# A transformer sandwich on one core: the first pair's projections made inside layer one, scatters in three groups, and another end of the attention call

## Chip, core and metric

The kernel runs on one core of one Trainium2 chip. The metric is the device time of one execution in microseconds (us). Engines are called as the profile calls them: PE is TensorE (PEld its weight loads), DVE is VectorE, ACT is ScalarE, POOL is GpSimd, and SP is SyncE, which here only issues transfers.

## Reference

The input is 4 sequences of 512 tokens of 256 features, in float32. Layer one is a linear attention with rotary embedding; layer two is ordinary causal attention with 32 query heads and 8 key/value heads of 64 features, and then a mixture of 8 experts of which each token takes two. Both layers sit in a residual with layer norms.

```python
def _L0_attn_ref(X, W_in, b_in, W_out, b_out):
    QKV = jnp.einsum('bsd,ed->bse', X, W_in) + b_in
    Q, K, V = jnp.split(QKV, 3, axis=-1)
    Q = rope(Q, rot_dim); K = rope(K, rot_dim)
    A = jnp.sum(feature_map(K) * V, axis=-2)
    Y = A[:, None, :] * Q
    return jnp.einsum('bsd,ed->bse', Y, W_out) + b_out + X

def attention(h, wq, wk, wv, wo):
    q = (h @ wq)...; k = (h @ wk)...; v = (h @ wv)...      # 32 heads of q, 8 of k and v
    scores = jnp.einsum('bhqd,bhkd->bhqk', q, k) / jnp.sqrt(jnp.float32(D))
    scores = jnp.where(causal, scores, jnp.finfo(scores.dtype).min)
    attn = jax.nn.softmax(scores, axis=-1)
    out = jnp.einsum('bhqk,bhkd->bhqd', attn, v)
    return out.transpose(0, 2, 1, 3).reshape(b, s, NH * D) @ wo

x = x + _layernorm(_L0_attn_ref(_layernorm(x), ...))
x = x + _layernorm(_L0_ffn_ref(_layernorm(x), ...))   # h = x + attention(rmsnorm(x)); h + moe(rmsnorm(h))
```

In `moe` the router's softmax over 8 experts picks two for a token, and `relu(t @ w1) * (t @ w3) @ w2` of each is added with its weight.

## The kernel before

The program is a chain of blocks with a barrier between them: `layer_one`, `attention`, `route`, `experts`, `combine`. In each block every engine has its own instruction list, written out by hand, and the lists meet only at semaphores. Nothing of a block starts before all engines have left the block ahead of it.

`layer_one` goes over 4 sequences b. Its last steps for a sequence are, in order: the second layer norm's root (`deviation("x1", b)`, ACT), scale and offset (`scale_x1`, DVE), `make_zn` and `make_z` (ACT, four instructions each), the transposes `turn_zn` (PE), and the normed input of layer two as a high and a low float32r part, `high_hT` (ACT) and `low_hT` (DVE). `keep["hT"]` holds both parts.

`attention` goes over 16 pairs t (sequence b = t // 4, pair k = t % 4 of two key/value heads). A pair has 8 units: par 0 or 1 for the two key/value heads, times 4 blocks of 128 queries u with 4, 3, 2, 1 blocks of keys. `AGENDA` is the order of steps in a unit, for PE, ACT and DVE alike:

- `score h` gives two matmuls of the next unit (L986, L987), then DVE takes the row's maximum against the causal mask (`largest`, L1337) and ACT the exponential (`exponential`, L1138). DVE waits for the mask and for `wo` at the start of the block (`consts_loaded`, 32), and PE does after its first four scores.
- `turn` transposes probabilities (L1051), `mix` multiplies them with v (L1061) and ACT takes the result to `outT` (L1180).
- `proj` makes a projection of the coming pair (L973, six float32r matmuls in three passes), which ACT takes to k_raw, q_raw or vT; POOL splits k and q into high and low parts (`split_k`, `split_q`) and the weights too (`split_weights`). Only the pair at hand and the next are held.
- `invert` and `inverse` turn the softmax sums into a transposed `inverseT`. SP stores it to DRAM and loads it again, spread over the partitions, as `scales` (`spread`); POOL multiplies `outT` by it into `scaledT` (`scale`, L1262). `rows u` multiplies the previous pair's `scaledT` by `wo` (L995), and DVE adds that to z.

The first pair has no pair ahead of it, so its five projections k, qa0, qb0, v, turnv and their splits stand at the start of the block. After the last pair PE makes the four `rows` of that pair, transposes z and makes the router's logits, and DVE goes through the routing (`soften`, `choose`, `place`).

From the second sequence on the previous sequence is routed meanwhile. POOL writes each token's row to its two experts' slots by indirect DMA: `scatter(b, c)` issues 4 of them and waits until they have landed. `scatter(b, 0)` stands in pair k = 3, `scatter(b, 1)` in pair k = 0 of the next sequence, each between the weights' splits and `split_k(t, 0)`; the last sequence's first two groups are both in the last pair. POOL's list in a pair is: `split_k(t,1)`, `split_q(t,1,0)`, `scale(t-1,1)`, `split_q(t,1,1)`, the splits of wkv and wq0, a scatter if there is one, `split_k(t,0)`, `split_q(t,0,0)`, `split_q(t,0,1)`, the split of wq1, `scale(t,0)`.

## Time and profile before

| | |
|---|---|
| median of 3 runs | 1405.38 us (1404.77 to 1405.68) |
| the profiled execution's own time | 1407.04 us |
| its span in the trace | 1405.2 us |
| layer one ends, attention's first instruction | 108.92 us, 109.43 us |
| attention's first maximum (DVE) | 128.21 us |
| router's logits of the last sequence taken | 917.73 us |
| PE busy over the span | 90% |

Times in the trace count from the start of the span. The table's places are starts of instructions, except for the end of layer one, which is the end of its last one. A window's row gives each engine's busy time in it and the clock that TensorE was granted as a share of 2.4 GHz: 1.00 is 2.4 GHz and 0.50 is 1.2 GHz.

### The profile page before, as it was taken

The page shows a single profiled execution, that of the slowest core. Times are in us where ns is not written, and L with a number is a line of the kernel's source. Part 1 is how long each engine was busy: PE and PEld are TensorE (multiplying, and loading weights), DVE is VectorE, ACT ScalarE, POOL GpSimd, SP SyncE. Part 2 cuts the span into 40 slices and gives each one's busy share as a digit, 9 for nine tenths or more (in the row PEclk, how much of TensorE's full clock was granted, in tenths as well). Part 3 has the DMA queues.
Part 4 walks back from the last instruction along what each step waited for, and adds up shares of the span by engine and source line. Part 5 has one row for each costly group of instructions (what it writes and reads, how often), then busy time and mean ns, then how long its engine had stood idle before and what let it go on. Part 6 is the DMA issues. An engine that isn't in the chain of part 4 may idle for free. (4 is left out here: it accounts for less than half of the span.)

```text
span 1405.2 us, 26302 instructions
## 1 busy us (share of the span) xinstructions
PE 1265.5 (90%) x8588; PEld 1047.0 (75%) x8588; DVE 863.1 (61%) x2347; ACT 841.8 (60%) x2157; POOL 696.3 (50%) x710
## 2 busy tenths in 40 slices
PE   6965999999999999999998999718999999999990
PEld 3643777777777777777776777518999999999990
DVE  4672555555567655577554586347777777777753
ACT  4563666666665665656665666316666666677653
POOL 4626777767766686776777667221222211212210
PEclk9987999999999999999999999958999999999995
DMA  9933111111111202111111110146766666666624
GB/s 271 270 94 115 33 52 32 46 42 44 39 54 35 66 24 61 39 46 47 47 54 39 42 44 21 56 136 218 210 209 206 207 203 200 201 201 202 208 46 127
DMA packets 131874, 150.52 MB, mean 107 GB/s; under 512 B 8256, under 2 KB 118208, under 8 KB 131776
## 3 DMA queue, kind: packets, MB, share of 16 engines
q1 hardware_dynamic: 123616, 139.05, 32.1%
q0 software_dynamic: 8160, 10.26, 4.2%
q8 instruction: 49, 0.80, 0.2%
q14 instruction: 49, 0.40, 0.1%
HBM read 117.14 MB, written 32.15 MB: 106 GB/s over the span
## 5 line engine op out<-in xcount | busy, mean ns | idle before, releaser
L1138 ACT ACTIVATE probs<-ps,shift 128x256 f32<-128x256 f32 (+3 forms) x512 | 267.0, 528 | 166.1 <-DVE shift L1337 160.5
L1337 DVE CUSTOM_DVE_ANT_0 ps<-ps,causal 128x256 f32<-128x256 f32 (+3 forms) x512 | 244.0, 511 | 192.0 <-PE ps L987 183.3
L1756 PE MATMUL ps<-rowsT_high,w_high 128*128 128x256 f32 x736 | 211.1, 287 | 2.3 <-DVE rowsT_low L1891 1.8
L1864 POOL DMA_INDIRECT sum_rows<-result,token x46 | 71.9, 1563 | 282.4 <-ACT result L1821 275.4
L1756 PE MATMUL ps<-rowsT_high,w_low 128*128 128x256 f32 x736 | 208.2, 283 | 0.0
L1756 PE MATMUL ps<-rowsT_low,w_high 128*128 128x256 f32 x736 | 208.0, 283 | 0.0
L986 PE MATMUL ps<-k_high,q_parts 128*128 128x256 f32 (+3 forms) x512 | 182.7, 370 | 13.4 <-issue 9.9
L1884 DVE TENSOR_TENSOR w_low<-w_raw,w_high 128x512 fp32r<-128x512 f32 x276 | 180.7, 684 | 14.0 <-ACT w_high L1799 14.0
L1051 PE MATMUL ps<-ident,probs 128*128 128x128 f32 x1280 | 183.1, 277 | 3.3 <-DVE probsT L1492 2.5
L1799 ACT CAST w_high<-w_raw 128x512 fp32r<-128x512 f32 x276 | 160.3, 616 | 25.2 <-PEq L1547 23.1
L1061 PE MATMUL ps<-probsT,v 128*64 128x256 f32 x1280 | 167.7, 390 | 2.6 <-DVE probsT L1492 2.2
L1051 PEld LDWEIGHTS ps<-ident,probs 128*128 128x128 f32 x1280 | 143.9, 141 | 32.7 <-issue 18.8
L987 PE MATMUL ps<-k_low,q_parts 128*128 128x256 f32 (+3 forms) x512 | 158.7, 323 | 0.0
L1756 PEld LDWEIGHTS ps<-rowsT_high,w_high 128*128 128x128 f32 x736 | 139.1, 189 | 2.9 <-DVE rowsT_low L1891 2.2
L1756 PEld LDWEIGHTS ps<-rowsT_high,w_low 128*128 128x128 f32 x736 | 140.0, 190 | 0.0
L1756 PEld LDWEIGHTS ps<-rowsT_low,w_high 128*128 128x128 f32 x736 | 139.9, 190 | 0.0
L1492 DVE COPY probsT<-ps 128x512 f32<-128x512 f32 x160 | 110.0, 687 | 47.8 <-PE ps L1051 47.4
L1061 PEld LDWEIGHTS ps<-probsT,v 128*64 128x64 f32 x1280 | 79.7, 136 | 75.7 <-issue 32.4
L995 PE MATMUL ps<-wo,scaledT 128*128 128x256 f32 x512 | 125.5, 390 | 7.2 <-POOL scaledT L1262 6.5
L986 PEld LDWEIGHTS ps<-k_high,q_parts 128*128 128x128 f32 x512 | 97.3, 190 | 44.4 <-issue 35.3
L1899 DVE TENSOR_TENSOR product<-relu,ps 128x512 f32<-128x512 f32 x92 | 62.6, 681 | 95.5 <-ACT relu L1810 95.5
L995 PEld LDWEIGHTS ps<-wo,scaledT 128*128 128x128 f32 x512 | 98.1, 195 | 22.0 <-issue 7.6
(201 smaller groups left out, 2733.4 us busy)
## 6 DMA issues: line engine op xcount, KB each, us to landing
w_raw<-in_w SPq DMA_DIRECT2D x69, 1024.0 KB, 5.0
slot_rows<-zeros SPq DMA_DIRECT2D x10, 1677.0 KB, 20.5
scales<-row_scales SPq DMA_DIRECT2D x128, 128.0 KB, 3.2
wq_raw<-in_wq SPq DMA_DIRECT2D x32, 256.0 KB, 2.8
rows<-slot_rows SPq DMA_DIRECT2D x23, 258.0 KB, 4.8
wkv_raw<-in_wkv SPq DMA_DIRECT2D x16, 256.0 KB, 2.8
x<-in_x SPq DMA_DIRECT2D x4, 512.0 KB, 6.0
wo<-in_wo SPq DMA_DIRECT2D x1, 2048.0 KB, 11.1
```

The costliest lines, as they stand in the source:

```text
L986: pe.matmul(ps[:, SCORES + h, 0:n], q_parts[:, par, h, at], k_high[:, par, 0:n], start=True, stop=False)
L987: pe.matmul(ps[:, SCORES + h, 0:n], q_parts[:, par, h, at], k_low[:, par, 0:n], start=False, stop=True).then_inc(scores_in_psum, 1)
L995: last = pe.matmul(ps[:, bank, 0:D], scaledT[:, x // 2, x % 2, u * P:(u + 1) * P], wo[:, bass.ds((t - 1) % PAIRS * 4 + x, 1), :].rearrange ...
L1051: last = pe.transpose(ps[:, TURN + n % 2, h * P:(h + 1) * P], probs[:, u % 2, h, j * P:(j + 1) * P], ident[:])
L1061: last = pe.matmul(ps[a * HD:(a + 1) * HD, MIX, 0:2 * P].rearrange("p (m q) -> p m q", q=P), v[:, j, par * HD:(par + 1) * HD], heads[:, a] ...
L1138: act.activation(probs[:, u % 2, h, 0:n], ps[:, SCORES + h, 0:n], ACT.Exp, bias=shift[:, u % 2, h:h + 1], scale=-1.0, accum_out=total[:, p ...
L1337: dve.tensor_tensor_reduce(bank, bank, causal[:, S - n:S], -float(HD) ** -0.5, -NEG, ALU.add, ALU.min, shift[:, u % 2, h:h + 1]).then_inc( ...
L1492: dve.tensor_copy(probsT[:, (n + 2 * par) % 4, :], ps[:, TURN, :]).then_inc(turned_taken[0], 1)
L1756: last = pe.matmul(ps[:, UP + m % 4, at:at + BLK], parts[x][a][:, par, c, m * P:(m + 1) * P], rowsT[b][:, par, c * BLK:(c + 1) * BLK], sta ...
L1799: act.copy(parts[x][0][:, par, i, k], raw[x][:, i, k]).then_inc(high_ready[x], 1)
L1864: pool.indirect_dma_start(dram["sum_rows"], bass.IndirectOffsetOnAxis(token[:, par, h:h + 1], 0), result[:, par, h, :], None, compute_op=A ...
L1884: dve.tensor_tensor(parts[x][1][:, par, i, k], raw[x][:, i, k], parts[x][0][:, par, i, k].bitcast(F32), ALU.subtract)\
```

## The change

Three edits in one.

1. The first pair. While layer one still runs, SP loads the first pair's wkv and wq0 behind the zero fills, into the tile `t_rows`, which is free then. POOL splits them after its last layer-one work. PE makes `project_first` k and qa after the last `make_y`, qb and v after `turn_zn(2)`, and the transposes of v after `turn_zn(3)`. ACT takes k, qa and the transposed v, DVE takes qb and v, and POOL splits k, qa and qb. The parts live in tensors that both blocks share. The attention block then begins with its first scores; of the weights only wq1 is loaded there ahead of the mask and `wo`. To make room, the tile `square` is halved, with a wait of ACT on its own earlier square.
2. The scatters. The eight indirect DMAs of a sequence go in groups of 3, 3 and 2, in pairs k = 3, k = 0 and k = 1; `set_tokens` moves from the start of pair k = 1 to just ahead of the first group. The last sequence's groups are all three in the last pair.
3. The end. In the last unit `rows 3` comes first. The last pair's second `scale` has no DRAM trip: a constant `spreader` lets PE spread `inverseT` over the partitions in 8 matmuls into PSUM (`spread_inverse`), and DVE multiplies from there (`scale_last`). The four last `rows` are made in two halves, `half_rows(u, 0)` from the first scaled tile and `half_rows(u, 1)` from the second.

```diff
@@ layer_one, SP, behind the zero fills
+            for name, source in (("wkv", "wkv"), ("wq0", "wq")):
+                sp.dma_start(first_raw[name], dram[source][0:1].rearrange("o (c p) n -> (o p) c n", p=P)).then_inc(first_loaded, 16)
...
@@ layer_one, PE
             make_y(3, 1)
+            project_first("k")
+            project_first("qa")
             pe.wait_ge(hT_done, 2)
             turn_zn(2)
+            project_first("qb")
+            project_first("v")
             pe.wait_ge(hT_done, 3)
             turn_zn(3)
+            turn_first_v()
@@ layer_one, ACT
             deviation("x1", 2)
+            take_first("k", 0, first["k_raw"][:])
             deviation("y", 3)
             make_zn(2)
+            take_first("qa", 1, q_raw[:, 0, :])
             make_z(2)
             high_hT(2)
             deviation("x1", 3)
             make_zn(3)
             make_z(3)
             high_hT(3)
+            take_first("turnv", 4, first["v"][:].rearrange("p t d -> p (t d)"))
@@ layer_one, DVE
             scale_x1(3)
+            dve.wait_ge(first_in_psum, 3)
+            dve.tensor_copy(q_raw[:, 1, :], ps[:, FIRST_BANK["qb"], :]).then_inc(first_taken["qb"], 1)
+            dve.wait_ge(first_in_psum, 4)
...
+            dve.tensor_copy(q0[:], ps[:, FIRST_BANK["v"], :]).then_inc(first_taken["v"], 1)
             low_hT(3)
@@ attention
+        LAST_UNIT = ["rows 3", "invert 1", "turn 0", "inverse 1", "mix 0"]
...
-            for x in WEIGHTS:
-                load(x, 0)
+            load("wq1", 0)
             sp.dma_start(causal[:], dram["causal"]).then_inc(consts_loaded, 16)
             sp.dma_start(wo[:], dram["wo"].rearrange("(k p) n -> p k n", p=P)).then_inc(consts_loaded, 16)
...
+            def half_rows(u, par):
+
+                for m in range(2):
+                    last = pe.matmul(ps[:, SCORES + u, 0:D], scaledT[:, par, m, u * P:(u + 1) * P],
+                                     wo[:, (PAIRS - 1) * 4 + 2 * par + m, :], start=(par + m == 0), stop=(par + m == 2))
...
+                for m in range(2):
+                    for u in range(UNITS):
+                        n = (2 * u + m) * 2
+                        last = pe.matmul(ps[:, TURN + m, u * P:(u + 1) * P], spreader[:, n:n + 2, :].rearrange("k a p -> k (a p)"), inverseT[:],
+                                         start=True, stop=True)
...
+            spread_inverse()
             pe.wait_ge(exp_done, 32 * ALL)
-            pe.wait_ge(inverse_taken, 2 * ALL)
-            pe.wait_ge(rows_added, (ALL - 1) * UNITS)
+            pe.wait_ge(scaled[0], ALL)
+            for u in range(UNITS):
+                half_rows(u, 0)
+            pe.wait_ge(scaled[1], ALL)
             pe.wait_ge(gate_scaled, 2)
-            rows(ALL, 0, SCORES + 0)
-            rows(ALL, 1, SCORES + 1)
+            half_rows(0, 1)
+            half_rows(1, 1)
             turn_z(0)
-            rows(ALL, 2, SCORES + 2)
+            half_rows(2, 1)
             turn_z(1)
             make_logits(0)
-            rows(ALL, 3, SCORES + 3)
+            half_rows(3, 1)
...
@@ attention, POOL
+            GROUPS = (0, 3, 6, TS * TOPK)
...
                     if routes(b) and k == 3:
+                        set_tokens(b)
                         scatter(b, 0)
-                    if k == 0 and b > 1:
-                        scatter(b - 1, 1)
+                    if k < 2 and b > 1:
+                        scatter(b - 1, k + 1)
...
                 else:
-                    scatter(b, 0)
-                    scatter(b, 1)
+                    set_tokens(b)
+                    for g in range(3):
+                        scatter(b, g)
...
@@ attention, DVE
+                dve.tensor_tensor(scaledT[:, 1], outT[:, 1], ps[:, TURN:TURN + 2, :], ALU.mult).then_inc(scaled[1], 1)
```

## Rows read from the trace of the kernel before

**Rows 1.** The page, first part: busy time, share and instructions.

```profile
PE 1265.5 (90%) x8588; PEld 1047.0 (75%) x8588; DVE 863.1 (61%) x2347; ACT 841.8 (60%) x2157; POOL 696.3 (50%) x710
```

**Rows 2.** Timeline, the start of attention: start us, duration us, engine, line, operation.

```profile
111.39 0.44 SPq L911 DMA_DIRECT2D wo<-in_wo  x1
...
128.21 0.70 DVE L1337 CUSTOM_DVE_ANT_0 ps<-ps,causal 128x512 f32<-128x512 f32 x1 [19.28 <-PE ps L987]
...
131.71 0.60 PE L986 MATMUL ps<-k_high,q_parts 128*128 128x512 f32 x1 [3.35 <-POOL q_parts L1251]
...
134.57 0.69 ACT L1138 ACTIVATE probs<-ps,shift 128x512 f32<-128x512 f32 x1
```

**Rows 3.** Timeline, the tail of layer one.

```profile
94.89 1.66 DVE L592 SCALAR_TENSOR_TENSOR x<-x,y_rstd 128x256 f32<-128x256 f32 x4
...
96.64 2.06 ACT L361 ACTIVATE z<-x,x_offset,x_rstd 128x256 f32<-128x256 f32 x4
...
107.51 1.41 DVE L606 SCALAR_TENSOR_TENSOR hT_low<-ps,ln,hT_high 128x512 fp32r<-128x512 f32 x2 [5.53 <-ACT hT_high L368]
```

**Rows 4.** Windows: engines' busy time, granted clock, DMA share, GB/s.

```profile
118.20:122.60 4.40, 3.73 (x10) 2.50 (x11) 0.00 (x0) 0.59 (x1) 3.74 (x4) 0.61 0.94 300
124.00:125.80 1.80, 1.65 (x6) 1.05 (x6) 0.00 (x0) 0.06 (x2) 1.44 (x3) 1.00 0.00 0
```

**Rows 5.** Timeline, the same DVE line an earlier time, and POOL beside it.

```profile
85.34 2.68 DVE L592 SCALAR_TENSOR_TENSOR x<-x,y_rstd 128x256 f32<-128x256 f32 x4
85.48 1.47 POOL L490 TENSOR_TENSOR qT<-q,qsw 128x512 f32<-128x512 f32 x1
```

**Rows 6.** The loads of `wo`: issue with KB and us to landing; the window's DMA.

```profile
wo<-in_wo SPq DMA_DIRECT2D x1, 2048.0 KB, 11.1
...
110.80:120.60 9.80, 5.42 (x12) 3.66 (x12) 0.00 (x0) 0.59 (x1) 5.78 (x7) 0.50 1.00 317
```

**Rows 7.** Timeline, POOL's scatter in pair 8, and what follows scatters in pairs 8, 9.

```profile
536.22 0.97 POOL L1279 DMA_INDIRECT slot_rows<-t_rows,slots  x1 [0.30 <-issue]
540.51 0.60 POOL L1234 CAST k_high<-k_raw 64x512 fp32r<-64x512 f32 x1 [3.32 <-DMA slot_rows<-t_rows,slots]
...
561.70 0.20 POOL L1270 COPY t_rows<-token_ids 128x8 f32<-128x8 f32 x1 [0.26 <-POOL scaledT L1262]
...
588.63 0.60 POOL L1234 CAST k_high<-k_raw 64x512 fp32r<-64x512 f32 x1 [5.71 <-ACT k_raw L1123]
```

**Rows 8.** Timeline, PE's third score after the scatters of pairs 7, 8, 12.

```profile
504.77 0.47 PE L986 MATMUL ps<-k_high,q_parts 128*128 128x512 f32 x1 [1.62 <-issue]
...
553.99 0.47 PE L986 MATMUL ps<-k_high,q_parts 128*128 128x512 f32 x1 [2.82 <-issue]
...
754.11 0.47 PE L986 MATMUL ps<-k_high,q_parts 128*128 128x512 f32 x1 [2.81 <-issue]
```

**Rows 9.** Window behind the wait at 553.99, columns as in rows 4.

```profile
555.00:558.70 3.70, 3.70 (x11) 2.47 (x11) 1.49 (x5) 1.45 (x4) 1.25 (x1) 0.54 0.23 73
```

**Rows 10.** Timeline, pair 9: POOL's last q split and PE's third score.

```profile
600.75 1.29 POOL L1251 TENSOR_TENSOR q_parts<-q_raw,q_parts 64x512 fp32r<-64x512 f32 x1 [0.18 <-POOL q_parts L1249]
...
605.06 0.39 PE L986 MATMUL ps<-k_high,q_parts 128*128 128x512 f32 x1
```

**Rows 11.** Timeline, the last pair and the end of attention.

```profile
884.84 0.96 POOL L1279 DMA_INDIRECT slot_rows<-t_rows,slots  x1 [4.64 <-DMA slot_rows<-t_rows,slots]
...
894.47 0.66 PE L1051 MATMUL ps<-ident,probs 128*128 128x128 f32 x4
...
902.57 2.34 POOL L1262 TENSOR_TENSOR scaledT<-outT,scales 128x1024 f32<-128x1024 f32 x1 [1.97 <-DMA scales<-row_scales]
...
905.05 6.20 PE L995 MATMUL ps<-wo,scaledT 128*128 128x256 f32 x16 [6.51 <-POOL scaledT L1262]
...
913.62 1.97 PE L995 MATMUL ps<-wo,scaledT 128*128 128x256 f32 x8
...
917.73 0.19 DVE L1538 COPY logits<-ps 128x32 f32<-128x32 f32 x1 [1.22 <-PE ps L1038]
```

More of the change, by code:

```diff
@@ L233, in turn_zn, with project_first, turn_first_v @@
                 last.then_inc(znT_in_psum, 1)
+            def project_first(name):
+                x = "wkv" if name in ("k", "v") else "wq0"
+                part = {"k": 0, "v": 1, "qa": 0, "qb": 1}[name]
+                pe.wait_ge(first[f"{x}_split"], 1)
+                pe.wait_ge(hT_done, 1)
+                pe.wait_ge(kv_taken, B * TS)
+                pe.wait_ge(q_taken, B * (DC + 1))
+                for c in range(DC):
+                    for i, j in PASSES:
+                        last = pe.matmul(ps[:, FIRST_BANK[name], :], first["parts"][x][i][:, c, part * P:(part + 1) * P],
+                                         keep["hT"][j][:, c, 0:S], start=((c, i, j) == (0, 0, 0)), stop=((c, i, j) == (DC - 1, *PASSES[-1])))
+                last.then_inc(first_in_psum, 1)
+            def turn_first_v():
+                pe.wait_ge(first_taken["v"], 1)
+                pe.wait_ge(first_taken["k"], 1)
+                for t in range(TS):
+                    last = pe.transpose(ps[:, FIRST_BANK["turnv"], t * P:(t + 1) * P], q0[:, t * P:(t + 1) * P], ident[:])
+                last.then_inc(first_in_psum, 1)
             pe.wait_ge(ident_loaded, 16)
@@ L760, in attention @@
         w_loaded = {x: sem(f"{x}_loaded") for x in WEIGHTS}
-        w_split = {x: sem(f"{x}_split") for x in WEIGHTS}
+        w_split = dict(wkv=first["wkv_split"], wq0=first["wq0_split"], wq1=sem("wq1_split"))
         proj_in_psum = sem("proj_in_psum")
@@ L853, in steps @@
         def steps(t, o):
-            for what, which in (step.split() for step in AGENDA[o]):
-                if skipped(t, (what, which)) or what == "score" and is_last(t) and o == 7:
+            for what, which in (step.split() for step in (LAST_UNIT if is_last(t) and o == 7 else AGENDA[o])):
+                if skipped(t, (what, which)):
                     continue
@@ L936, in free_bank @@
             def free_bank(t, use):
-                before = [u for u in USES[:USES.index(use)] if not skipped(t, u)]
+                uses = LAST_USES if is_last(t) else USES
+                before = [u for u in uses[:uses.index(use)] if not skipped(t, u)]
                 if not before:
@@ L1183, in unit @@
                         take_zT(b, j)
-            for name in ("k", "qa0", "qb0", "v", "turnv"):
-                take(-1, name)
             for h in range(GR):
```

153 lines of the change are left out of this document (105 added, 48 removed).

## The prediction

> **What bounds the kernel.** I read the page first: PE is busy for 90% of the span [rows 1], so time can only come from places where PE waits, and the change touches three of them. Then I read the timeline at each place, and windows for TensorE's clock. A count of PE's waits over 0.35 us in attention shows a steady stretch of pairs with none, and the waits that there are lie at the block's start, behind the scatters and at the block's end.
>
> At the start, DVE's first maximum stands at 128.21, and PE's third score waits another 3.35 us for POOL's second q split [rows 2]; the fourth exponential starts at 134.57. The last instruction of layer one ends at 107.51 + 1.41 = 108.92 [rows 3]. So 25.6 us pass in which PE does little but the first pair's projections.
>
> Behind scatters, PE's third score of the coming pair shows waits of 1.62, 2.82 and 2.81 us in pairs 7, 8 and 12 [rows 8]; pair 11 is like pair 7. They are put down to "issue", but POOL's last q split ends 0.1 us before the matmul each time, so it is the split that is late, and it is late because it stands behind four scatters and their landing.
>
> At the end, PE's row work waits until 905.05 for a POOL multiplication that waits for the DRAM trip of the softmax scales, and then runs at a mixed clock, 6.20 us for the first two `rows` against 1.97 us for one later [rows 11].
>
> **Start.** Removed from the block: five projections, their evictions, two weight splits and three k and q splits. What does not move is `wo`: DVE's first maximum waits for it, and in the kernel before that wait is covered by the projections. Now it is uncovered, and sets the start.
>
> First layer one's end. A projection is six matmuls, 1.65 us at the full clock [rows 4], or 3.3 at half. PE has no work from about 91.4 to 96.9, and the two it gets there fit. ACT's copy of qa comes between `make_zn(2)` and `make_z(2)` at 96.64 [rows 3], where ACT has work without a gap until `high_hT(2)`, on which the rest hangs: +0.6, the 0.59 of a copy (ACT in the first row of the windows) [rows 4]. The other copies fall into gaps: k's before ACT needs `y`'s moments, qb's and v's while DVE waits 5.53 us for `hT_high` [rows 3], turnv's beside DVE's last `low_hT`. The projections of qb and v must end before `turn_zn(3)` can start about 105: from 99 on they take 3.3 to 6.6 us, so even at half clock they just fit. A gain is possible as well: if they keep the clock up, `turn_zn(3)` takes less. POOL's splits of k take 4.4 us [rows 4]; three such from 94 on end near 108, before the block does. I take +0.5, bounds -0.5 and +2: layer one ends at 109.4.
>
> One of DVE's instructions pays for POOL's new work. L592 takes 1.66 us for four with POOL idle [rows 3] and 2.68 with POOL's qT beside it [rows 5], so the last `add_x` may cost 1.0 more. ACT, busy with `high_hT(2)` until then, hides about all of it. The Trainium skill, "SBUF — State Buffer", section "Who interferes with whom", has this as a rule: a DVE instruction with two SBUF inputs and a GpSimd one that reads SBUF share a read port, and the second to issue waits. The two rows agree; by the rule alone, with nothing hiding it, the layer's end would be 1.0 later and the forecast 1386.
>
> Then `wo`. It was issued 111.39 - 108.92 = 2.47 us after the layer's end [rows 2]; two issues of about 0.44 each ahead of it are gone, so now at 109.4 + 1.6 = 111.0. It landed 11.1 us after issue, while the queue moved 317 GB/s [rows 6]. Ahead of it are now 0.5 MB less, 0.52/317 = 1.65 us: 9.45 us, landing at 120.5. Against that, the next pair's wkv and wq0 are issued right behind it instead of some 3 to 5 us later, since their splits are done; if they share fully, 1.65 us are lost again, 122.2. I take 121.3. DVE's four maxima follow each other by 0.7 or less [rows 2], so the fourth exponential starts at about 124.2 instead of 134.57: 10.4 us gained.
>
> PE has then idled since its first four scores and restarts at 1.2 GHz, as in the kernel before at 131.71, where a score took 0.60 against 0.47 later [rows 2, 8]; the half clock of rows 9 lasted over 3 us. That stretch now falls where PE is the bound: 3 us at half speed lose 1.5. Start: -10.4 + 1.5 = -8.9, bounds -7 and -11.
>
> **Scatters.** One indirect DMA costs POOL 0.97 + 0.30 = 1.27 us, and from the last one's start to the next instruction it is 4.3 [rows 7]. Groups of three take one off in pairs 7, 8, 11 and 12. In pairs 7 and 11 `set_tokens` comes in, 0.20 + 0.19 of wait = 0.4 [rows 7]. PE's waits there are longer than 1.27 apart from that, so they shrink one for one: 2 x 0.9 + 2 x 1.27 = 4.3 us. After the 2.82 us wait in pair 8 TensorE fell to a mean of 0.54 for 3.7 us [rows 9], which cost 3.7 x 0.46 = 1.7 us; behind the 1.62 us of pair 7 no window shows less than 1.00. With 1.55 left of the wait in pair 8, I count the 1.7 as saved. Middle: -6.0. Bounds: 0 for the clock and a third DMA that lands as late as the fourth did, -1; and -7.5.
>
> The third group goes into pairs 9 and 13. `split_k` there waits 5.71 us for k anyway [rows 7]. Two DMAs need 0.9 + 1.27 + 4.3 to 5.3 = 6.5 to 7.5 us, so the splits come 0.8 to 1.8 later. The last of them ended at 602.04 against PE's use at 605.06 [rows 10]: 3.0 of slack, cost 0, and if the landing takes 3 us more, about 1.5 per pair.
>
> **End.** PE starts the last unit's transposes at 894.47 [rows 11]. Now `rows 3` comes first, 1.97: 896.5. Then DVE's addition and reciprocal, the transposition, ACT's copy, `mix` and its eviction: `outT` complete near 898.8. The spreading is 8 matmuls of 128 columns; four transposes of that width took 0.66, so 1.3, or 2.5 if each is two passes as in L995: 1.8, done by 900.3. The first halves are two `rows` in size, 3.9. They need POOL's `scale(15, 0)`: with three waits instead of two POOL's last scatter lands near 898 (second group from 884, third from 892, by 4.64 + 0.96 behind each group's last [rows 11]), plus 2.34: 900.7. So the halves run 900.7 to 904.6, and DVE's multiplication (1024 columns: four DVE instructions of 256 took 1.66 [rows 3], POOL's took 2.34) is hidden behind them. After that four second halves of 0.98, with two transposes of z and one pair of logits between them, 1.4: 909.9. From the end of the last `rows`, 913.62 + 1.97, to DVE's logits at 917.73 it is 2.1 us, as before: 912.0. End: -5.7, bounds -4 (the clock falls in the gaps) and -7.
>
> What follows, routing and experts, has the same instructions in the same order.
>
> **Sum.** -8.9 - 6.0 - 5.7 = -20.6. The profiled execution took 1407.04 with a span of 1405.2; the median of the runs is 1405.38. The terms are differences, so the span should be 1384.6, and against the median I predict 1385.0.
>
> **Rivals.**
> - *The constants lag further.* The next pair's three weight loads (0.79 MB) all go through beside `wo`: 2.5 us later. For it: nothing holds them back now. Against: they stand behind it in one queue. 1387.5. Chance 0.13.
> - *The landing sets the scatter's wait, not the number.* Then the middle gives 1 to 2 us and the clock still falls in pair 8: 1389. For it: landings vary, 3.32 against 4.64 of wait [rows 7, 11]. Against: the issues are 1.27 apart whatever the landing. 0.10.
> - *The third group stalls pairs 9 and 13*, 1.5 each or more: 1388. Against: the slack of 3.0. 0.05.
> - *Layer one grows by 2 us or more*, through the shared port or late weights behind the zero fills, so that the move only changes where PE waits: 1387. 0.07.
> - *More than forecast.* PE's clock is up sooner, `turn_zn(3)` is faster, the halves start earlier: 1380 or less. 0.04.
> - *Slower than before.* PE restarts at 1.2 GHz at about 122 into steps that hand over between engines, and does not come up. PE-bound work at half clock takes double, so the gain of 20.6 is gone once it stays down for 41 us of running time, to about 163, and all of the first two pairs would give about +20: 1425. For it: PE has never been idle for about 10 us ahead of pair 0. Against: PE stayed low for only 3.7 us in pair 8, with the same kind of steps [rows 9]. 0.02.
>
> **Numbers.** The forecast, with all three parts paying, has 0.59, and its own range is 1381.5 to 1388. The range for 8 in 10 runs from 1380.5 to 1391, which takes in the lagging constants, the landing rival and most of the port's. 0.2% or 2.8 us is about what this measurement can tell from no change. Faster 0.97, same 0.01, slower 0.02.
>
> **What would show it.** `wo`'s landing and DVE's first maximum within 0.3 us of each other near 121; layer one's end at 109 to 110; PE's third-score waits at 0.7, 1.5, 0.7 and 1.5 us with no window under 1.00 in pair 8; none in pairs 9 and 13; the logits taken 5 to 6 us sooner after the last unit's start, at 17.5 us behind it, and no `scales` load after it. The prediction is wrong if the first maximum comes before 119 or after 123, if POOL's q splits still end as late, or if PE's clock stays at half through the first pair.

## The result, and the profile after

The changed kernel takes 1385.2 us (median, 1383.1 to 1390.9) where the kernel before took 1405.5 beside it: a ratio of 0.985, 95% interval 0.983 to 0.9875. The forecast was 1385.0. Its profiled execution took 1386.14 with a span of 1384.3, 20.9 less than the span before. The total is right; two of the three terms under it are not, and they miss in opposite directions.

To see that, three moments are read off the timeline of each kernel: DVE's copy of pair 0's first softmax inverse, which ends the start; the same copy of pair 15, which ends the middle; and DVE's `logits` copy, which ends attention. From `slots` to the end of the span it is 477.0 us before and 477.6 after, which is why the three stretches below add up to 21.4 us and the span lost 20.9.

| us | before | after | measured | forecast |
|---|---|---|---|---|
| start, to the first inverse of pair 0 | 150.85 | 144.15 | -6.70 | -8.9 |
| middle, from there to that of pair 15 | 724.68 | 715.69 | -8.99 | -6.0 |
| end, from there to the logits | 42.20 | 36.48 | -5.72 | -5.7 |

**Layer one's tail.** Timeline of the kernel after, DVE and POOL, in its last 25 us; it answers to [rows 3, 5].

```profile
84.85 4.06 DVE L665 SCALAR_TENSOR_TENSOR x<-x,y_rstd 128x256 f32<-128x256 f32 x4
86.52 0.69 POOL L570 CAST wkv_high<-t_rows 128x512 fp32r<-128x512 f32 x1
87.29 1.33 POOL L571 TENSOR_TENSOR wkv_low<-t_rows,wkv_high 128x512 fp32r<-128x512 f32 x1
...
97.69 0.56 ACT L415 COPY t_rows<-ps 128x512 f32<-128x512 f32 x1
...
108.50 1.41 DVE L679 SCALAR_TENSOR_TENSOR hT_low<-ps,ln,hT_high 128x512 fp32r<-128x512 f32 x2 [3.39 <-ACT hT_high L409]
```

`add_x(2)` takes 4.06 us instead of the 2.68 of [rows 5], with POOL's weight splits beside it, and ACT's copy of qa its 0.56. The layer ends at 109.91, 1.0 later than before, where 0.5 was forecast. But `add_x(2)` itself starts 0.5 us sooner in this execution (84.85 against 85.34). From its start to the layer's end it is 25.06 us instead of 23.58, so the change costs the layer 1.5 us.

**The start of attention.** SP, DVE, ACT and PE, then the load of `wo` (KB, us from issue to landing); answers to [rows 2, 6].

```profile
111.36 0.43 SPq L993 DMA_DIRECT2D wo<-in_wo  x1
...
123.30 0.70 DVE L1437 CUSTOM_DVE_ANT_0 ps<-ps,causal 128x512 f32<-128x512 f32 x1 [13.39 <-DMA wo<-in_wo]
...
125.02 0.66 PE L1069 MATMUL ps<-k_high,q_parts 128*128 128x384 f32 x1 [10.88 <-ACT probs L1240]
...
126.10 0.69 ACT L1240 ACTIVATE probs<-ps,shift 128x512 f32<-128x512 f32 x1
```

```profile
wo<-in_wo SPq DMA_DIRECT2D x1, 2048.0 KB, 11.7
```

`wo` is issued 0.36 us later than forecast, at 111.36, and lands not 9.45 but 11.7 us after its issue, at about 123.1; DVE's first maximum goes 0.2 behind it, at 123.30 for a forecast of 121.3. The releaser is the one forecast: `wo` sets the start. The fourth exponential starts 8.5 us sooner, not 10.4. Then PE runs at 1.2 GHz, as the windows say (from:to, length, busy time of PE, PEld, DVE, ACT and POOL, granted clock, DMA share, GB/s):

```profile
124.00:130.00 6.00, 4.79 (x16) 4.09 (x17) 4.21 (x14) 4.25 (x12) 0.00 (x0) 0.50 0.04 8
130.00:132.00 2.00, 2.00 (x11) 1.64 (x11) 0.36 (x2) 1.45 (x5) 0.00 (x0) 0.79 0.00 0
132.00:134.00 2.00, 2.00 (x19) 1.39 (x18) 1.32 (x3) 1.14 (x3) 1.28 (x3) 1.00 0.00 0
```

**Scatters.** The waits of PE from 480 to 780 us, by what ended them (us in total, times, longest). First the kernel before, then the one after:

```profile
PE ps L986 <- issue: 9.9, 5, 2.8
```

```profile
PE ps L1069 <- issue: 2.6, 4, 1.0
```

One of the five is a wait that the prediction doesn't list. It stands in pair 12, at an earlier score than that of [rows 8]:

```profile
749.59 0.47 PE L986 MATMUL ps<-k_high,q_parts 128*128 128x512 f32 x1 [1.05 <-issue]
```

So 7.3 us of waits are gone in the scatter pairs. With the 1.7 us of the clock behind pair 8, which is at 1.00 there now, that is the 9.0 of the middle. The single waits after are 1.04, 0.32, 0.91 and 0.36 us in pairs 7, 8, 11 and 12; 0.7, 1.5, 0.7 and 1.5 had been forecast. It is pairs 8 and 12 that gained too much, and POOL's and SP's timeline in pair 8 says where, against [rows 7]:

```profile
527.50 0.97 POOL L1385 DMA_INDIRECT slot_rows<-t_rows,slots  x1 [0.30 <-issue]
530.55 0.60 POOL L1336 CAST k_high<-k_raw 64x512 fp32r<-64x512 f32 x1 [2.08 <-DMA slot_rows<-t_rows,slots]
...
528.72 2.56 SPq L976 DMA_DIRECT2D scales<-row_scales  x4
```

From the start of the last indirect DMA to POOL's `k_high` it is 3.05 us, not the 4.29 of before. In pair 9 the third group costs nothing: POOL still waits for k, as the forecast had it.

```profile
577.11 0.61 POOL L1336 CAST k_high<-k_raw 64x512 fp32r<-64x512 f32 x1 [3.25 <-ACT k_raw L1225]
```

**The end**, PE and POOL, answering to [rows 11]:

```profile
878.77 1.99 PE L1078 MATMUL ps<-wo,scaledT 128*128 128x256 f32 x8
...
881.07 2.34 POOL L1364 TENSOR_TENSOR scaledT<-outT,scales 128x1024 f32<-128x1024 f32 x1 [6.45 <-PE ps L1078]
...
882.47 2.05 PE L1100 MATMUL ps<-inverseT,spreader 16*128 16x128 f32 x16
884.44 7.13 PE L1086 MATMUL ps<-wo,scaledT 128*128 128x256 f32 x24
...
896.32 0.19 DVE L1646 COPY logits<-ps 128x32 f32<-128x32 f32 x1 [1.21 <-PE ps L1142]
```

The logits come 17.55 us after the last unit's first instruction; 17.5 was forecast. POOL waits for `rows 3` to have used `scaledT`, not for the last scatter.

### The profile page after: what moved, and what is told of

Read it like the earlier page. It is cut to its first block and busy times, and to the rows that moved or that the text cites. A ratio compares the mean times of both kernels' runs of the same rounds, so it can differ in the third digit from the quotient of the medians.

```text
span 1384.3 us, 26325 instructions
## 1 busy us (share of the span) xinstructions
PE 1264.2 (91%) x8604; PEld 1049.2 (76%) x8604; DVE 866.7 (63%) x2350; ACT 840.0 (61%) x2155; POOL 694.9 (50%) x710
## 5 line engine op out<-in xcount | busy, mean ns | idle before, releaser
L1078 PE MATMUL ps<-wo,scaledT 128*128 128x256 f32 x480 | 113.9, 380 | 0.0
L1880 PE MATMUL ps<-w_high,gatedT_high 128*128 128x256 f32 x368 | 105.0, 285 | 3.4 <-DVE gatedT_low L2013 1.0
## 6 DMA issues: line engine op xcount, KB each, us to landing
slot_rows<-zeros SPq DMA_DIRECT2D x10, 1677.0 KB, 19.8
wo<-in_wo SPq DMA_DIRECT2D x1, 2048.0 KB, 11.7
```

Of the source, the lines that this page charges most:

```text
L1078: last = pe.matmul(ps[:, PROJ, 0:D], scaledT[:, x // 2, x % 2, u * P:(u + 1) * P], wo[:, bass.ds((t - 1) % PAIRS * 4 + x, 1), :].rearrange ...
L1880: last = pe.matmul(ps[:, DOWN + h, 0:D], gatedT[a][:, m, h * P:(h + 1) * P], parts["w2"][b][:, par, m, :], start=((m, a, b) == (0, 0, 0)), ...
```

## The experiments

All have the same landmarks, from their profiled executions. "Start", "middle" and "end" are the stretches of the table above. Every ratio below is against runs of the kernel before made beside it; their medians lie between 1405.5 and 1407.0.

| kernel | layer one ends | first maximum | start | middle | end | span | median of its runs |
|---|---|---|---|---|---|---|---|
| before | 108.92 | 128.21 | 150.85 | 724.68 | 42.20 | 1405.2 | 1405.5 |
| changed | 109.91 | 123.30 | 144.15 | 715.69 | 36.48 | 1384.3 | 1385.2 |
| changed, again | 109.46 | 120.46 | 140.54 | 715.38 | 36.48 | 1379.9 | 1383.2 |
| start alone | 109.29 | 121.16 | 141.00 | 723.41 | 41.64 | 1393.4 | 1395.3 |
| old scatter | 109.83 | 121.94 | 141.74 | 723.27 | 34.79 | 1387.6 | 1394.5 |
| old end | 111.02 | 122.75 | 143.18 | 714.97 | 41.09 | 1386.5 | 1389.6 |
| groups alone | 109.26 | 130.64 | 150.54 | 714.66 | 42.47 | 1395.1 | 1397.5 |
| mask alone | 110.12 | 114.61 | 134.86 | 720.07 | 34.79 | 1377.5 | 1378.8 |
| loads held | 109.54 | 122.20 | 143.13 | 715.94 | 36.48 | 1383.7 | 1385.6 (one run) |
| PE kept busy | 110.93 | 123.40 | 142.47 | 723.66 | 38.12 | 1392.1 | 1394.0 (one run) |
| groups 2, 3, 3 | 110.76 | 123.90 | 145.16 | 713.89 | 38.11 | 1384.5 | 1382.7 |
| POOL's work alone | 109.84 | 132.30 | 151.87 | 725.97 | 42.09 | 1407.4 | 1409.3 (one run) |
| scales held | 109.35 | 131.58 | 150.98 | 716.47 | 41.50 | 1396.0 | 1397.8 |
| mask and 2, 3, 3 | 110.26 | 114.81 | 135.30 | 715.81 | 36.48 | 1375.1 | 1376.8 |

### The parts, one by one

The changed kernel with the scatter of before:

```diff
-            GROUPS = (0, 3, 6, TS * TOPK)
-            def scatter(b, g):
+            def scatter(b, c):
...
-                    if k < 2 and b > 1:
-                        scatter(b - 1, k + 1)
+                    if k == 0 and b > 1:
+                        scatter(b - 1, 1)
```

> The changed kernel with the scatters in two groups of four again. The two traces put 9.0 us of the gain between pair 7 and pair 13. If the groups alone made that, this kernel takes about 1394 (9 more than the changed one), pairs 7, 8, 11 and 12 lose 0.5, 4.2, 1.0 and 3.5 again, and TensorE falls to half clock once behind pair 8. If it is worth what the prediction summed, 6.0, it takes 1391. If the middle moved because all stands at other times than before, and not for the groups, it stays near 1386.

Measured: 1394.5 us, ratio to the kernel before 0.9925 (0.9905 to 0.994). The middle is 723.27, within 1.5 of the kernel before, and PE's waits are back at 1.63, 2.79, 1.70 and 2.73 us. So the middle's gain goes when the groups go. (The profiled execution is the fastest of the four, 1389.4: 7.6 us of middle are lost in it, and its start and end are 2.4 and 1.7 us shorter than in the changed kernel's first profile.) What differs from the kernel before is where TensorE's clock fell: behind the wait in pair 12 and not behind that in pair 8, and not in the end stage either, where both the changed kernel's profiles show a fall. The end is 1.69 us shorter for it: the 24 matmuls of `half_rows` take 5.45 us here and 7.13 in the changed kernel. Windows of this kernel, the second of them in pair 12 and the last over the end stage:

```profile
544.00:546.00 2.00, 1.39 (x6) 1.22 (x7) 0.50 (x1) 0.00 (x0) 1.53 (x3) 1.00 0.00 0
...
742.00:744.00 2.00, 2.00 (x5) 1.55 (x6) 0.78 (x3) 0.08 (x1) 1.82 (x2) 0.50 0.00 0
...
884.00:900.00 16.00, 15.21 (x91) 12.85 (x89) 5.66 (x15) 2.88 (x8) 2.54 (x2) 1.00 0.01 2
```

and of the changed kernel's end stage:

```profile
884.00:886.00 2.00, 2.00 (x10) 1.66 (x9) 1.22 (x1) 0.00 (x0) 0.00 (x0) 0.79 0.00 0
886.00:888.00 2.00, 2.00 (x6) 1.56 (x5) 0.00 (x0) 0.00 (x0) 0.00 (x0) 0.50 0.00 0
888.00:890.00 2.00, 2.00 (x9) 1.67 (x9) 0.00 (x0) 0.00 (x0) 0.00 (x0) 0.85 0.00 0
```

The changed kernel with the end of before:

```diff
-        LAST_UNIT = ["rows 3", "invert 1", "turn 0", "inverse 1", "mix 0"]
+        LAST_UNIT = [s for s in AGENDA[7] if not s.startswith("score")]
...
-            spread_inverse()
...
-            half_rows(0, 1)
-            half_rows(1, 1)
+            rows(ALL, 0, SCORES + 0)
+            rows(ALL, 1, SCORES + 1)
```

> The changed kernel with the old last unit, the DRAM trip of the last scales, POOL's second multiplication and whole rows. By the prediction and by both traces 5.7 us are lost: about 1391. The logits are then taken 23.3 us behind the last unit's first PE instruction instead of 17.5. Rival: part of the gain comes from POOL's multiplication having moved ahead, which the third group would undo; then under 5.

Measured: 1389.6 us, ratio 0.989 (0.987 to 0.991). The end is 41.09 instead of 36.48, so the new end with one clock fall in it is worth 4.6 us here. That is under 5, as the rival had it, but not for the rival's reason: POOL's multiplication starts 3.8 us behind the last unit's first instruction, as in the kernel before. The logits come 22.2 us behind the last unit's first instruction instead of 23.3, and the first two `rows` take 5.09 us where they took 6.20 in [rows 11]. The old end spreads with the clock, from 41.09 to 42.47 in the six kernels that have it, and the new one from 34.79 without a fall to 38.12. The most that the new end gave is 7.4 (34.79 against 42.20).

The kernel before with the three groups and nothing else:

```diff
+            GROUPS = (0, 3, 6, TS * TOPK)
+            def scatter(b, g):
...
-                    if k == 0 and b > 1:
-                        scatter(b - 1, 1)
+                    if k < 2 and b > 1:
+                        scatter(b - 1, k + 1)
```

> The kernel before with the groups of 3, 3 and 2 alone. If groups are worth 9.0 wherever the stage stands: 1396.5. By the prediction's sum: 1399.4. The difference between this and the first of these runs tells whether the parts add up. In pairs 9 and 13 no wait of PE over 0.5 us is expected from either.

Measured: 1397.5 us, ratio 0.994 (0.992 to 0.996). The middle is 714.66, 10.0 less than before, with no window under 1.00 in pairs 8 and 12. With the start of before, the groups alone thus give more than the 6.0 that the prediction had for them.

The changed kernel with the scatter and the end of before, so that only the start is left:

```diff
-            GROUPS = (0, 3, 6, TS * TOPK)
-            def scatter(b, g):
+            def scatter(b, c):
...
-            half_rows(0, 1)
+            rows(ALL, 0, SCORES + 0)
```

> The changed kernel with the old scatter in two groups of four and the old end, so that only the first pair's projections and parts in layer one are left of the change. Theory (the three parts add): the start is worth 6.7 us in the profile (first inverse of pair 0 at 144.15 against 150.85), so 1405.4 - 6.7 = 1398.7 us, between 1397 and 1400.5, with TensorE's four waits at the third score back at about 1.6, 2.8, 1.7 and 2.8 us, and from the second inverse of pair 15 to the logits 21 to 22 us. As forecast before the result the start was worth 8.9: 1396.5. Rival: part of the start's gain is given back or multiplied in the scatter pairs because the DMAs then meet SP's loads at another time; then it is over 1402 or under 1396.

Measured: 1395.3 us, ratio 0.992 (0.990 to 0.995), below the interval that I had set from the one profile after. The first maximum comes at 121.16 and the start ends at 141.00, 9.9 us earlier than before, so here the start is worth more than in the changed kernel's own profile, and more than the 8.9 of the prediction. The rival's "under 1396" came true, but not in the scatter pairs, as the rival had it: the middle is 723.41. The start is the same code in both. Therefore the changed kernel was run again:

> The changed kernel once more, unaltered, for the spread: the same landmarks within 0.5 us of each other would say that the profile shown is typical; where the clock of TensorE falls in another place (pair 8, pair 12 or the end stage) the stretch that has it is 1.5 to 2 us longer. Expected 1383 to 1387 us, with the fall in one of these places. If wo lands other than 11.7 us after its issue, the first inverse of pair 0 moves by as much.

Measured: 1383.2 us, ratio 0.983 (0.980 to 0.986). Middle and end are within 0.3 us of the first profile. The start is 3.6 us shorter. Of that, 2.4 come from `wo`, which lands 9.3 us after its issue instead of 11.7, 0.45 from layer one's end, and 0.8 from the stretch behind the first maximum (20.08 us instead of 20.85):

```profile
120.46 0.70 DVE L1437 CUSTOM_DVE_ANT_0 ps<-ps,causal 128x512 f32<-128x512 f32 x1 [11.00 <-DMA wo<-in_wo]
```

```profile
wo<-in_wo SPq DMA_DIRECT2D x1, 2048.0 KB, 9.3
```

Over the seven profiles whose start is the changed kernel's (two of the changed kernel; old scatter, old end, loads held, groups 2, 3, 3, start alone) the start ends between 140.5 and 145.2, mean 142.7, and `wo` takes 9.3 to 11.7 us. Against 150.5 to 151.0 in the three without any of it (before, groups alone, scales held) that is -8.1 on average, from -5.6 to -10.3.

Three things spread in these starts. Layer one reaches `add_x(2)` anywhere from 84.2 to 85.9 us; the difference is there before 53 us and is not the change's. The landing of `wo` spreads by 2.4 us. And the half clock behind the first maximum lasts longer in some than in others, which is priced below. The landing holds a surprise besides: it takes 10.6 us on average in the seven, and 10.4 to 11.1, on average 10.7, in the four kernels with the start of before (before, groups alone, scales held, POOL's work alone), in which 0.5 MB more stands ahead of it.

### What stands behind the start

SP waits for the constants before it issues the next pair's weights, so that nothing is behind `wo` in its queue:

```diff
             sp.dma_start(wo[:], dram["wo"].rearrange("(k p) n -> p k n", p=P)).then_inc(consts_loaded, 16)
+            sp.wait_ge(consts_loaded, 32)
             for x in WEIGHTS:
```

> The changed kernel, but SP issues the next pair's weight loads only after wo has landed. wo landed 11.7 us after its issue in the changed kernel, although 0.5 MB less stood ahead of it than before, where it took 11.1. If the loads right behind it share the engines with it, it lands 1.6 us or more sooner here, 10 us after issue or less, and the first maximum stands 11.5 us or less behind the block's first instruction (12.9 in the changed kernel). If the landing of wo is its own 2 MB and a spread between runs, it stays between 10.4 and 11.7.

Measured: one run of 1385.6 us. `wo` lands 11.0 us after its issue, inside the 9.3 to 11.7 of the kernels that hold nothing. The next loads don't lengthen its landing by an amount that one run can show against that spread. The window of this kernel ahead of the landing at 121.97, with a DMA share of 0.12, says more:

```profile
120.00:122.00 2.00, 0.00 (x0) 0.00 (x0) 0.00 (x0) 0.00 (x0) 0.00 (x0) 0.50 0.12 38
```

In the last two microseconds the 16 DMA engines are busy for 12% of the time, and DVE waits for what is left of `wo`. So bytes divided by the queue's rate, as in the forecast's 0.52/317, don't price this landing. The rival "the constants lag further" had the right place; its reason isn't shown.

DVE waits for the mask alone, and PE for `wo` where it first multiplies by it:

```diff
+        causal_loaded = sem("causal_loaded")
...
-            sp.dma_start(causal[:], dram["causal"]).then_inc(consts_loaded, 16)
+            sp.dma_start(causal[:], dram["causal"]).then_inc(causal_loaded, 16)
...
                 at_least(pe, scaled[1], t, 1, 0)
+                pe.wait_ge(consts_loaded, 16)
...
-            pe.wait_ge(consts_loaded, 32)
...
-            dve.wait_ge(consts_loaded, 32)
+            dve.wait_ge(causal_loaded, 16)
```

> The changed kernel, but DVE waits for the mask alone at the start of attention, and PE for wo only ahead of the first rows, which stand in pair 1. If wo is all that holds the first maximum (landing 11.7 us after issue), the maximum comes at about 114.3 instead of 123.3, 9 us sooner, and PE no longer idles for 11 us, so that the half clock up to 130.4 shrinks: 9 to 10.7 us less, about 1375. If something else is right behind wo (wq1's split, the table load, the splits of the next pair), less than 7.

Measured: 1378.8 us, ratio 0.982 (0.979 to 0.984), 6.4 us under the changed kernel's first median and 4.4 under its second (1378.1 to 1383.5 against 1381.7 to 1390.9 for the eight runs of the changed kernel). The first maximum waits for the mask and comes at 114.61:

```profile
114.61 0.70 DVE L1438 CUSTOM_DVE_ANT_0 ps<-ps,causal 128x512 f32<-128x512 f32 x1 [4.50 <-DMA causal<-in_causal]
```

The start ends at 134.86, 9.3 us before the changed kernel's first profile, so `wo`'s landing was its bound. But 4.4 us are given back in the middle: the landing waits of POOL are 3.20 and 3.86 us in pairs 8 and 12 and the clock falls in pair 12. The end has no fall and gives 1.7 of them back.

To price the half clock, PE does 85 transposes of the identity into a free bank while it waits for `wo`:

```diff
             for h in range(GR):
                 score(0, 0, h)
+            for n in range(BUSY):
+                pe.transpose(ps[:, PROJ, n % 4 * P:(n % 4 + 1) * P], ident[:], ident[:])
```

> The changed kernel with 85 transposes of the identity into a free bank between PE's first four scores and its wait for the constants. It leaves the result as it is. In the changed kernel PE resumed at 1.2 GHz and had 2.4 GHz again at 130.4; from the first maximum to pair 0's first inverse it took 20.85 us. If the half clock is what the restart costs (prediction: 1.5 us), that stretch is 19.0 to 19.5 here. If the steps there wait for each other whatever the clock, it stays at 20.8; if the transposes are too many, PE comes late and it is longer.

Measured: one run of 1394.0 us. The windows behind `wo`'s landing are at 1.00 and from the first maximum to the first inverse it is 19.07 us against 20.85, so the half clock costs 1.8 us in the changed kernel's first profile, for 1.5 forecast. That is not a constant. In the seven profiles named above the clock is back 5.2 to 8.4 us behind the first maximum, and the stretch takes 19.8 to 21.3 us in the same order, which makes 0.7 to 2.2 us. Here are the windows in which it comes back, of the kernel with the start alone (first maximum at 121.16, stretch 19.84) and of that with groups of 2, 3 and 3 (123.90, 21.26):

```profile
126.00:128.00 2.00, 2.00 (x10) 1.81 (x10) 1.13 (x5) 1.06 (x2) 0.00 (x0) 0.89 0.00 0
...
132.00:134.00 2.00, 2.00 (x15) 1.49 (x14) 0.70 (x2) 1.09 (x2) 0.60 (x1) 0.92 0.00 0
```

In the middle the same kernel loses 8.0 against the changed one: PE's waits are back at 1.42, 1.88, 0.88 and 2.82 us, the clock falls in pairs 8 and 12 (0.50 in the last two windows below), although its scatters have groups of three. So groups of three don't ensure the middle's gain.

```profile
122.00:126.00 4.00, 3.45 (x28) 2.89 (x26) 2.60 (x9) 1.80 (x5) 0.00 (x0) 1.00 0.43 105
...
546.00:548.00 2.00, 2.00 (x6) 1.64 (x5) 0.67 (x3) 1.45 (x4) 0.62 (x1) 0.50 0.06 15
744.00:746.00 2.00, 2.00 (x7) 1.55 (x6) 1.04 (x4) 1.45 (x4) 1.00 (x1) 0.50 0.00 0
```

For layer one's end, the kernel before got four POOL operations of the weight splits' size and nothing else; their result isn't used:

```diff
             add_q(3)
+            into = keep["t_rows"][:].rearrange("p t k d -> p (t k d)")
+            for n in range(2):
+                link(pool.tensor_copy(into[:, n * 512:n * 512 + 512], cos_ch[:]))
+                link(pool.tensor_tensor(into[:, 1024 + n * 512:1536 + n * 512], cos_ch[:], into[:, n * 512:n * 512 + 512], ALU.subtract))
```

> The kernel before with four POOL operations (two copies, two subtractions of 128 x 512, from a table into a free tile) behind its last layer-one work, where the change puts the weights' splits. They compute nothing that is used. In the changed kernel the four row operations of add_x(2) on DVE took 4.06 us against 2.68. If POOL beside them is the cause, they take about 4 here too, and layer one ends 0.8 to 1.4 later than at 108.92. If the cause is the data or the projections on PE, nothing moves.

Measured: one run of 1409.3 us. DVE's `add_x(2)` takes 4.05 us instead of 2.68, without projections or copies, and layer one ends at 109.84:

```profile
84.90 4.05 DVE L596 SCALAR_TENSOR_TENSOR x<-x,y_rstd 128x256 f32<-128x256 f32 x4
```

From the start of `add_x(2)` to the layer's end it is 24.94 us. In the three kernels with layer one as before (before, groups alone, scales held) it is 23.58 each time, and in the ten with the change 25.06 or 25.07. So POOL's work beside DVE makes 1.4 of the 1.5 us, and copies, projections and their gain in the clock come to 0.1 together. It hit not the last `add_x`, which took 1.66 us again, but the one before. The Trainium skill, "SBUF — State Buffer", section "Who interferes with whom", calls the port pair that DVE and GpSimd share an exclusive lock; the 1.4 us more of these four instructions agree.

### What stands behind the middle

Groups of two, three and three:

```diff
-            GROUPS = (0, 3, 6, TS * TOPK)
+            GROUPS = (0, 2, 5, TS * TOPK)
```

> The changed kernel with groups of 2, 3 and 3. PE's wait in pairs 7 and 11 was 1.04 and 0.91 us; one indirect DMA less ahead of them takes 1.27 off, so they vanish, 2 us less in all. Pairs 9 and 13 get a third DMA; by the prediction's slack of 3.0 us against 2.1 to 3.1 of delay, they cost nothing or just begin to. About 1383.3 against 1385.2. Rival: pairs 9 and 13 stall for 1 us each, and nothing is won.

Measured: 1382.7 us, ratio 0.982 (0.980 to 0.984), 2.5 us under the changed kernel's first median and 0.6 under its second, which is too little to tell from no change. The waits of pairs 7 and 11 are gone, those of pairs 8 and 12 are 0.41 and 0.83, pairs 9 and 13 show none, and the middle is the shortest of all, 713.89.

That left why pairs 8 and 12 gained so much, and why they lost it again in the kernels with the mask alone and with PE kept busy. Here is the time in us from the start of the last indirect DMA of a group to POOL's `k_high`, and in brackets how long after that DMA SP issued the first of its four `scales` loads:

| kernel | pair 7 | pair 8 | pair 11 | pair 12 |
|---|---|---|---|---|
| before | 4.01 (-2.2) | 4.29 (-0.3) | 4.58 (-1.4) | 5.31 (-0.5) |
| changed | 4.42 (-1.1) | 3.05 (+1.2) | 4.90 (-0.5) | 3.12 (+1.5) |
| mask alone | 4.46 (-1.2) | 4.17 (-0.7) | 4.25 (0.0) | 4.81 (-0.5) |
| PE kept busy | 4.78 (-1.1) | 4.58 (-0.5) | 4.85 (-0.6) | 5.90 (-0.7) |
| groups 2, 3, 3 | 4.23 (+0.2) | 3.19 (+0.9) | 3.84 (+0.6) | 3.32 (+0.8) |
| scales held | 2.77 (+2.7) | 2.62 (+2.5) | 3.15 (+3.0) | 2.84 (+2.7) |

Where the loads come 0.8 us or more behind the last indirect DMA, it takes 2.6 to 3.3 us; where they come before it, 4.0 to 5.9 (down to 3.7 in kernels not listed). Between the two it is 3.6 to 4.9. The last line is the experiment that tests it. It is the kernel before, with four DMAs in a group, and SP holds the loads until the indirect DMAs so far have landed:

```diff
                 at_least(sp, scaled[par], t, 1, 0)
+                b, k = t // PAIRS, t % PAIRS
+                if par == 0 and b > 0 and k == 3 and not is_last(t):
+                    sp.wait_ge(scattered, 16 * TS * (TOPK * (b - 1) + 1))
+                if par == 0 and b > 1 and k == 0:
+                    sp.wait_ge(scattered, 16 * TS * TOPK * (b - 1))
```

> The kernel before with one edit: in pairs 7, 8, 11 and 12 SP holds its four scales loads back until the indirect DMAs issued so far have landed. Theory (the scales loads beside the scatter are what makes its landing late; it is why the middle gained 9.0 instead of 6.0): from the start of the last indirect DMA to POOL's k_high it was 4.01, 4.29, 4.58 and 5.31 us in pairs 7, 8, 11 and 12 of the kernel before, and 3.05 and 3.12 in pairs 8 and 12 of the changed kernel, where the loads were issued 1.2 to 1.5 us behind the last DMA. With the loads held it is 2.8 to 3.3 in all four, the waits of TensorE at the third score come to about 0.7, 1.7, 0.3 and 0.7 us, their sum from 8.9 to about 3.5 to 4.5, and the time from 1405.4 to about 1400 us (1397 to 1402). Rival: the landing is the indirect DMAs' own, four of them taking longer than three; then it stays at 4.0 to 5.3 us, the waits stay, and the time is 1405 us. Third possibility: the scales come too late for POOL's multiplication that uses them and this moves the wait to TensorE's rows step; then it is over 1406.

Measured: 1397.8 us, ratio 0.994 (0.992 to 0.996), as much as the groups alone gave. In pair 12:

```profile
729.52 0.97 POOL L1284 DMA_INDIRECT slot_rows<-t_rows,slots  x1 [0.30 <-issue]
732.36 0.60 POOL L1239 CAST k_high<-k_raw 64x512 fp32r<-64x512 f32 x1 [1.88 <-DMA slot_rows<-t_rows,slots]
...
732.25 2.56 SPq L899 DMA_DIRECT2D scales<-row_scales  x4
```

and the same place in the kernel before:

```profile
735.35 0.97 POOL L1279 DMA_INDIRECT slot_rows<-t_rows,slots  x1 [0.31 <-issue]
740.66 0.60 POOL L1234 CAST k_high<-k_raw 64x512 fp32r<-64x512 f32 x1 [4.34 <-DMA slot_rows<-t_rows,slots]
...
734.88 2.60 SPq L894 DMA_DIRECT2D scales<-row_scales  x4
```

PE's waits from 480 to 780 us fall from 9.9 to 3.1 (0.35, 1.26 and 1.49 us in pairs 7, 8 and 12; 0.7 had been expected for the last), the middle from 724.68 to 716.47, and no window in pairs 8 and 12 is under 1.00:

```profile
PE ps L991 <- issue: 3.1, 3, 1.5
```

So the loads beside the scatter make its landing late, and not the number of indirect DMAs. The Trainium skill, "DMA: Bandwidth & Descriptors", section "Queues, rings and completion order", says that a DMA engine with work in several queues takes turns between them packet by packet; the landings of 2.6 to 3.2 us with the loads held, against 4.0 to 5.3, agree with such turns, but don't show the turns themselves.

SP issues the loads when its store of `inverseT` to DRAM has landed: in pair 8 of the kernel before the store is issued at 531.88 and the loads at 535.95. The store goes out at the same place everywhere, 5.6 to 6.0 us behind the first inverse of pairs 8 and 12. In the changed kernel the loads follow it by 4.2 and 4.5 us and so come behind the last indirect DMA; in the kernels with the mask alone and with PE kept busy they follow by 2.2 to 2.5 and come ahead of it. Why the store lands sooner there stays open.

Two things weren't run: the changed kernel with the loads held, and a POOL that goes on to `split_k` without waiting for the landing. `split_k` doesn't touch the rows that the transfers read, and `free_rows` waits for all landings before they are written again, so by the code that wait could stand there alone.

Last, the mask edit, which had paid, and the groups of 2, 3 and 3, which had cost nothing, were run together.

> The changed kernel with both edits that were each faster or no slower alone: VectorE waits for the causal mask only (TensorE waits for wo at the first rows step, a pair later), and the eight indirect DMAs of a batch are issued in groups of 2, 3 and 3. Theory: the mask edit brings the first inverse of pair 0 to about 135 us (134.9 in its own profile against 144.2 in the changed kernel), and the groups take the waits of TensorE at the third score of pairs 7 and 11 away (1.04 and 0.91 in the changed kernel), so 1378.8 - 2.0 = 1376.8 us, between 1375 and 1378.5, and in the profile the stretch from pair 6's first inverse to pair 15's is 436 or less (437.2 in the changed kernel, 441.2 with the mask edit alone). Rival: the stretch is set by when the indirect DMAs land against SP's four scales loads and by where TensorE's clock falls, which vary from run to run; then the two edits do not add and the time stays at 1378 to 1381 us.

Measured: 1376.8 us (1375.2 to 1377.2), ratio 0.978 (0.975 to 0.981), the fastest of all: 8.4 us under the changed kernel's first median, 6.4 under its second and 5.9 under that of groups 2, 3, 3, from which it differs by the mask edit alone. The start ends at 135.30. The stretch from pair 6 to pair 15 is 437.0, where 436 or less was expected, against 441.2 with the mask alone; PE's waits are 0.90 and 1.52 in pairs 8 and 12, for here, too, the loads went ahead of the last DMA (-0.4 and -0.5 us).

## Why the prediction was right, and where it was not

- **`wo` sets the start.** Right. The releaser of DVE's first maximum is `wo` in every profile that has the new start and waits for it, 0.2 us behind the landing each time, and without that wait the maximum comes at 114.61.
- **The size of the start** (-8.9). The step that failed is `wo`'s landing, "9.45 us" after issue and 121.3 in the end. It took the 11.1 us of [rows 6] as a fixed time less what is no longer ahead. In this kernel's profiles the same transfer takes 9.3 to 11.7 us with the same things ahead of it, so the term has a spread of 2.4 us of its own, and the profile after drew its upper end. Nor does the subtraction show: with 0.5 MB less ahead, `wo` took 10.6 us on average against 10.7. Over seven profiles the start was worth 8.1, so 8.9 was 0.8 too much on average and 2.2 too much in the profile shown. The first maximum at 123.30 lies 0.3 beyond the limit that I had named for being wrong.
- **Layer one's end** (+0.5). It was +1.0 on the two profiles' clocks and +1.5 counted from `add_x(2)`; the rest was an early start of this execution. The step that failed is the shared port. It was seen, but put on the last `add_x`, where ACT hides it. POOL's weight splits came earlier, beside `add_x(2)`, for 1.4 us. A part came back as forecast: the projections kept the clock up, and `turn_zn(3)` took 1.07 us instead of 1.94.
- **The half clock** (1.5). Right in place; 1.8 in this profile, and 0.7 to 2.2 over the seven.
- **Scatters** (-6.0). The step that failed is that the landing stays as it was while one DMA of 1.27 us goes. In pairs 8 and 12 the landing itself shrank, by 1.24 and 2.19 us, since there the last of three DMAs was out before SP's `scales` loads; in pairs 7 and 11 it grew by 0.4 and 0.3. With the 4.3 us of issues and the 1.7 of the clock, that is 6.0 + 3.4 - 0.7 = 8.7 for 9.0 measured. The rival "the landing sets the scatter's wait" had the right object and the wrong sign.
- **Pairs 9 and 13** (0). Right: in pair 9 POOL still waits 3.25 us for k behind the third group.
- **The end** (-5.7). Right in sum, by errors that cancel. The forecast had POOL's last indirect DMAs about 892 and their landing near 898, and POOL's multiplication behind that, 3.9 us after the last unit's first instruction. The last one started at 873.66, 5.1 us ahead of that unit, and the multiplication, which `rows 3` released, started 2.3 us behind its first instruction. Besides, the 24 matmuls at the full clock take 5.45 us; without a fall the logits come 15.9 us behind that instruction (883.94 to 899.80 with the old scatter). A clock fall of 1.7 us, which the forecast had only as a bound, brought it back to 17.5.
- **The total.** The start gave 2.2 us less than forecast and the middle 3.0 more, and the two cancelled, which is luck. The second profiled execution, with the earlier `wo`, took 1381.72, still inside the range.

## What to carry to other kernels

Before pricing a DMA that becomes uncovered, look at its time in every profile of the kernel at hand, and ask who really needs it: one wait for two constants cost 4 to 6 us here. Two traces of the same code start a late stage at different times, so take a difference from an instruction that the change can't have moved: here the layer's tail took 23.6 us without the change and 25.1 with it in every profile, while the layer's end came anywhere from 109.3 to 111.0 in kernels with the same layer one. When a queue's landing is in the path, look for what another queue issues beside it, within a microsecond; moving that by some instructions gave as much as cutting the scatter in three. And read how often TensorE's clock falls in a stretch, not only behind the wait at hand: a fall that is removed in one place may come in another.

## What was not expected of the hardware

A load of 2 MB, `wo`, took 9.3 to 11.7 us from issue to landing in profiles of the same code. Indirect DMAs landed in 2.6 to 3.3 us when SP's four loads of 128 KB were out of their way and in up to 5.9 when not. With 0.5 MB less ahead, `wo` came no sooner, and ahead of one of its landings the DMA engines were busy for only 12% of two microseconds. TensorE's clock fell to 1.2 GHz in every profile somewhere between 540 us and the last `rows`: in pair 8, 11 or 12 or in the end stage, and up to three times in one. In the new end stage a fall cost 1.7 us (36.48 against 34.79), and 3.3 where it was longer (38.11). What decides on the place isn't settled. The changed kernel had it in the end stage in both its profiles, and the two kernels with the start changed and the scatter of before in pair 12. It fell behind a wait of 2.0 us in pair 12 of the kernel with the mask alone, and a window at the full clock can follow a wait of 2.8 us.
